# Routed chunks in turns over the experts, and a parameter chain that starts before the ranking

## The chip, the cores and the metric

The kernel runs on one core of a Trainium2 chip. The metric is device time in microseconds (us), from the run's start to its end. Of three runs of the kernel before, the median is 818.79 us (815.72 to 823.59).

## The reference, cut to what matters

Two layers work on 4096 tokens of width 128 (4 batches of 1024). All numbers are float32.

```python
xn = layernorm(x)                                   # layer 0
x  = x + s4d_conv(xn) + moe0(xn)                    # convolution, and 2 of 8 experts per token
xn = layernorm(x)                                   # layer 1
x  = x + attention(xn) + moe1(xn)                   # column softmax, and all 8 experts

# s4d_conv: K[h, l] = 2 Re sum_n Ct[h, n] exp(dtA[h, n] l); y = K * xn by FFT; layernorm(xn + y + xn D) ln_w + ln_b
# moe0:     logits = xn Wg.T; top 2 of 8; softmax over the two
#           out = sum over the two of gate * (silu(xn W1) * (xn W2)) W3          hidden size 341
# moe1:     w = max(softmax(xn Wg + bg) - sigmoid(xn Wt + bt) / 8, 0), normed; sum of w gelu(xn W1 + b1) W2
```

Layer 0's experts are routed: each token goes to two of them, 8192 rows in all.

## The kernel before, in words

**Engines and order.** The program is written engine by engine (PE for matmul, DVE for vector work, ACT for activations, POOL for indirect transfers, SP for DMA issues). Each engine runs its own list in order, and semaphores join the lists. There is no planner: the order in the code is the order of the work.

**Start.** SP loads x in 8 groups of four 128-token tiles. PE turns each group, ACT copies it (`xt_copy`), PE computes the 8 logits per token; DVE takes the moments (`moments0`), ACT a square root (`root0`), DVE refines it (`scale0`), ACT normalises (`normalise0`).

**Ranking.** When all logits are there, DVE finds the two best experts of each token (L1098 to L1114). PE counts and ranks the rows of each expert, and DVE turns ranks into slots (L1124 to L1142): each expert's rows stand in chunks of 512 slots in DRAM (`x_slots`), expert after expert, 23 chunks at most. DVE then writes small tables (L1144 to L1161): the number of chunk pairs, each chunk's expert (`expert_of`), and how many blocks of scatters chunk 0 waits for (`first_blocks`).

**Scatters.** POOL sends 64 indirect transfers (L641), two for each tile, in tile order; after each quarter of the tiles has landed it counts one block (`blocks_done`).

**Parameter chain.** In between, DVE computes the convolution kernel's parameters: an exponential by a polynomial (`expm1_start`, `expm1_rest`, L984 to L1011), phases (L1017 to L1038), the discretisation (L1043 to L1082), angles (L1186 to L1198), powers (L1204 to L1207) and two halves of power tables (`doublings`, L1220 to L1248). ACT gives Tanh, Exp and Sin for it, and copies the spectra of x. PE multiplies the tables (L1917), places the kernel (L1928) and transforms it (L1939). The expert weights of layer 0 pass through at the same time: ACT rounds them (`w0_high`), DVE takes the remainder (`w0_low`, L1167), SP stores both parts (L497), one expert after the other, two buffers.

**Routed stage.** It runs over the used chunks (19 for these inputs). `all_chunks` writes a body for each: eleven bodies in line, a loop of pairs, four bodies in line. A body q works on chunk q and prepares q+1 to q+3. SP issues in body q, in this order: the input rows of chunk q+3 (`x_load`, L517), the third part of the up weights of q+2 (L511), the store of chunk q-1's output (L544), two up-weight parts of q+3, the down weights of q+2 (L514), in bodies 2 to 9 a group of x for the residual (L570), and outside the loop a piece of layer 1's expert weights (`piece_load`, L578), which ACT rounds (`weights_high`) and DVE splits in the next body. Before an expert's weights, SP reads the expert's number from memory into a register:

```python
def expert(q):
    return sp.value_load(expert_of[0:1, bass.ds(q, 1)], min_val=0, max_val=E - 1)
def x_load(q, s):
    sp.dma_start(xc[:, s], x_slots[bass.ds(q * W, W)]...).then_inc(xc_in[s], 16)
...
sp.wait_ge(blocks_done, sp.value_load(first_blocks[0:1, 0:1], min_val=1, max_val=BLOCKS))
x_load(0, 0)
sp.wait_ge(blocks_done, BLOCKS)
x_load(1, 1)
```

PE turns the rows of a chunk (L1948), multiplies the up weights in three passes (L1846 to L1848) and the down weights (L1969); DVE multiplies the two halves of the hidden layer and, between, the spectra with the convolution kernel (L1317 to L1334). Then the convolution is turned back (L2045), and layer 1 follows, which the change leaves as it is.

Of the kernel before, what the change touches and what calls it, by code (L numbers as in the profile page):

```python
# [90 lines left out]
def program(nc, x, state_params, log_dt, skip, ln_w, wg0, w0, lag_row, prefix,  # L91
            dft_fwd, dft_inv, wqk_t, wv, wg1, gate_bias, w1_1, b1, w2_1, b2, out):
    ctx = ExitStack()
    with ctx:
# [23 lines left out]
        first_blocks = sb("first_blocks", [P, 1], mybir.dt.int32)  # L118
# [34 lines left out]
        expert_f = tmp("expert_f", [P, NC])  # L153
        base = tmp("base", [P, 7, NB, HH])
# [3 lines left out]
        tk = tmp("tk", [P, 9 * T * E + 4 * T])  # L158
        wqk_sb = tmp("wqk_sb", [P, 2, P])
        wsmall = tmp("wsmall", [P, GW])  # L160
        prefix_sb = tmp("prefix_sb", [P, 2, T * E + E])
        counts = tmp("counts", [P, 2, P])
# [96 lines left out]
        m1, p1, m2, p2 = (tk[:, 9 * T * E + i * T:9 * T * E + (i + 1) * T] for i in range(4))  # L259
# [22 lines left out]
        blocks_known = sem("blocks_known")  # L282
# [185 lines left out]
        def _(sp):  # L468
# [4 lines left out]
            sp.dma_start(prefix_sb[:], prefix).then_inc(route_in, 16)  # L473
# [31 lines left out]

            def expert(q):
                return sp.value_load(expert_of[0:1, bass.ds(q, 1)], min_val=0, max_val=E - 1)
# [8 lines left out]
            def x_load(q, s):  # L516
                sp.dma_start(xc[:, s], x_slots[bass.ds(q * W, W)].rearrange("(p t) r -> p t r", t=4)).then_inc(xc_in[s], 16)  # L517
# [3 lines left out]
            sp.wait_ge(slots_done, 3)  # L521
# [6 lines left out]
            sp.wait_ge(blocks_known, 1)  # L528
            sp.wait_ge(blocks_done, sp.value_load(first_blocks[0:1, 0:1], min_val=1, max_val=BLOCKS))
            x_load(0, 0)  # L530
            sp.wait_ge(blocks_done, BLOCKS)
            x_load(1, 1)
            sp.wait_ge(khat_mm, M)
            sp.wait_ge(xct_done, 1)
            x_load(2, 0)
# [5 lines left out]
            def y_store(q, s):  # L541
                sp.wait_ge(y_copied, q + 1)
                sp.sem_inc(sp_turn, 1)
                sp.dma_start(y_slots[bass.ds(q * W, W)].rearrange("(p t) h -> p (t h)", t=4), yo[:, s].rearrange("p t h -> p (t h)")  # L544
                             ).then_inc(y_stored[s], 16)

            def chunk_loads(q, k, s, left, turn):
                if turn == TURNS - 2:
                    sp.wait_ge(products_done, PAIR + 2 * STEPS)
                    sp.dma_start(inv, dft_inv).then_inc(inv_in, 16)  # L550
                if left == 3:
                    sp.wait_ge(xct_done, q + 2)
                    x_load(q + 3, 1 - s)
# [130 lines left out]
        def _(act_e):  # L684
# [41 lines left out]
            for g in range(G):  # L726
                xt_copy(g)
                if g == 4:
                    root0(0)
# [4 lines left out]
            copy(counts[:], ps[:, 6, 0:2 * P].rearrange("p (a t) -> p a t", a=2)).then_inc(counts_copied, 1)  # L734
            for g in range(4, G):
                normalise0(g)
            for e in range(2):
                w0_high(e)
            act_e.wait_ge(qk_mm, 1)
# [3 lines left out]
            for n in range(2):  # L743
                spectrum_copy(n)
# [1548 lines left out]
```

## Time and profile before

| what | value |
|---|---|
| runs, median (lowest to highest) | 818.79 us (815.72 to 823.59) |
| profiled execution, its time | 818.68 us |
| its span in the trace | 816.8 us |
| granted TensorE clock, mean share | 0.968 |
| busy: PE, weight load, DVE, ACT, POOL | 92%, 75%, 81%, 66%, 17% |
| chain that ended last: PE, DVE, issue | 79%, 16%, 2% |

The span is the time between the first and the last instruction of the profiled execution. Busy shares are means over all stages: the start, up to about 126 us, is set by DVE and by short products on PE, the routed stage (about 126 to 276 us) and layer 1 by PE. The chain that ended last is followed back from the last instruction to what released each step.

### The profile page before, as it was taken

What the parts mean: (1) busy time and instruction counts of PE and PEld (TensorE: products, weight loads), DVE (VectorE), ACT (ScalarE), POOL (GpSimd) and SP (SyncE); (2) the same over time, 40 slices, a digit from 0 to 9 for tenths busy, and PEclk for the clock granted to TensorE, in tenths of its full rate; (3) what the DMA queues carried; (4) which work ended last, traced back from release to release, by engine and by line L of the source; (5) the groups of instructions that cost most, each with busy time, mean ns of one, the idle gap of its engine ahead of it and who ended that gap; (6) DMA issues with size and microseconds to landing.
All of it is one profiled execution on the core that took longest, in us unless ns stands there. A gap on an engine that the chain in (4) does not pass through costs nothing.

```text
span 816.8 us, 11653 instructions
## 1 busy us (share of the span) xinstructions
PE 753.5 (92%) x3905; PEld 616.6 (75%) x3905; DVE 663.2 (81%) x1572; ACT 540.6 (66%) x926; POOL 141.9 (17%) x138
## 2 busy tenths in 40 slices
PE   9791376999999998989999999999999999999998
PEld 8540365888888646868888888888888887999997
DVE  4689967899937689999899899978777778877775
ACT  3763122344434368878899899889999997665663
POOL 0077771000000254643044000000000000000000
PEclk9996588899999999999999999999999999999999
DMA  9775622689976512413032112112221210000000
GB/s 309 292 259 184 205 88 82 194 269 284 280 220 192 165 39 66 90 31 103 23 102 80 41 39 62 45 44 47 54 46 46 52 26 0 15 14 20 14 21 26
DMA packets 81273, 85.15 MB, mean 104 GB/s; under 512 B 7360, under 2 KB 59840, under 8 KB 80960
## 3 DMA queue, kind: packets, MB, share of 16 engines
q1 hardware_dynamic: 76672, 75.87, 31.0%
q0 software_dynamic: 4096, 8.40, 3.6%
q8 instruction: 30, 0.49, 0.2%
q10 hardware_dynamic: 448, 0.17, 0.1%
q14 instruction: 27, 0.22, 0.1%
HBM read 59.12 MB, written 25.30 MB: 103 GB/s over the span
## 4 chain that ended last, share of the span: by engine, by line
PE 79%; DVE 16%; issue 2%; DMA 1%; ACT 1%; SPq 0%; DVEq 0%
PE ps L1846 20%; PE ps L1847 19%; PE ps L1848 19%; PE ps L1969 6%; PE ps L2045 3%; PE ps L2192 3%; DVE hid_lo L1772 2%; PE ps L1862 2%; PE ps L2219 1%; PE ps L1948 1%; PE ps L1939 1%; PE ps L1868 1%; DMA wraw<-w 1%; DVE xn L1447 1%; DVE wc L1167 1%
## 5 line engine op out<-in xcount | busy, mean ns | idle before, releaser
L1772 DVE TENSOR_TENSOR hid_lo<-hid,hid_hi 128x512 fp32r<-128x512 f32 x256 | 175.8, 688 | 44.6 <-ACT hid_hi L887 41.8
L886 ACT ACTIVATE hid<-ps,b_sb 128x512 f32<-128x512 f32 x256 | 176.7, 690 | 44.7 <-PE ps L1848 25.0
L887 ACT ACTIVATE hid_hi<-ps,b_sb 128x512 fp32r<-128x512 f32 x256 | 174.6, 682 | 0.0
L1846 PE MATMUL ps<-hid_hi,w_lo 128*128 128x512 f32 x256 | 101.4, 396 | 4.4 <-DVE hid_lo L1772 4.2
L1846 PE MATMUL ps<-xt_hi,w_lo 128*128 128x512 f32 x256 | 102.7, 401 | 1.4 <-DVE xn L1439 1.4
L1848 PE MATMUL ps<-hid_hi,w_hi 128*128 128x512 f32 x256 | 100.2, 391 | 0.0
L1848 PE MATMUL ps<-xt_hi,w_hi 128*128 128x512 f32 x256 | 100.1, 391 | 0.0
L1847 PE MATMUL ps<-xt_lo,w_hi 128*128 128x512 f32 x256 | 100.0, 391 | 0.0
L1847 PE MATMUL ps<-hid_lo,w_hi 128*128 128x512 f32 x256 | 99.9, 390 | 0.0
L798 ACT ACTIVATE act<-ps 128x512 f32<-128x512 f32 (+1 forms) x57 | 34.0, 597 | 82.6 <-PE ps L1848 82.6
L664 POOL DMA_INDIRECT u_both<-y_slots,slot x56 | 64.9, 1160 | 86.1 <-DVE hid_lo L1772 70.6
L641 POOL DMA_INDIRECT x_slots<-xn,slot x64 | 67.5, 1055 | 56.7 <-DVE pairs L1150 37.5
L1846 PEld LDWEIGHTS ps<-hid_hi,w_lo 128*128 128x128 f32 x256 | 48.1, 188 | 19.9 <-DVE hid_lo L1772 9.7
L1279 DVE TENSOR_TENSOR hid<-act,ps 128x512 f32<-128x512 f32 (+1 forms) x57 | 39.0, 685 | 27.9 <-ACT act L798 27.2
L1969 PEld LDWEIGHTS ps<-wd,hid 128*128 128x128 f32 (+1 forms) x456 | 57.9, 191 | 5.0 <-DVE hid L1279 1.4
L1969 PE MATMUL ps<-wd,hid 128*128 128x128 f32 (+1 forms) x456 | 59.7, 275 | 1.2 <-DVE hid L1279 1.2
L685 ACT ACTIVATE pt_hi<-ps 128x512 fp32r<-128x512 f32 x64 | 35.0, 598 | 35.3 <-PE ps L2192 35.3
L1846 PEld LDWEIGHTS ps<-xt_hi,w_lo 128*128 128x128 f32 x256 | 48.3, 189 | 11.5 <-DVE xn L1439 1.8
L1846 PE MATMUL ps<-xct_hi,wc 128*128 128x512 f32 (+1 forms) x114 | 50.6, 443 | 6.3 <-issue 4.0
L1848 PEld LDWEIGHTS ps<-xt_hi,w_hi 128*128 128x128 f32 x256 | 48.2, 188 | 10.4
L1848 PEld LDWEIGHTS ps<-hid_hi,w_hi 128*128 128x128 f32 x256 | 48.2, 188 | 10.3
L1847 PEld LDWEIGHTS ps<-hid_lo,w_hi 128*128 128x128 f32 x256 | 48.2, 188 | 9.5
(342 smaller groups left out, 1532.0 us busy)
## 6 DMA issues: line engine op xcount, KB each, us to landing
gate_row<-gates_dram SPq DMA_DIRECT2D x64, 256.0 KB, 4.7
wc<-w_split SPq DMA_DIRECT2D x57, 256.0 KB, 3.6
w_split<-wc SPq DMA_DIRECT2D x8, 768.0 KB, 3.6
x_slots<-prod SPq DMA_DIRECT2D x11, 512.0 KB, 7.2
xc<-x_slots SPq DMA_DIRECT2D x19, 256.0 KB, 4.3
y_slots<-yo SPq DMA_DIRECT2D x19, 256.0 KB, 4.2
wst<-w SPq DMA_DIRECT2D x16, 256.0 KB, 4.4
wd<-w SPq DMA_DIRECT2D x19, 192.0 KB, 2.8
```

Source lines behind the costliest of these rows:

```text
L641: nc.gpsimd.indirect_dma_start(x_slots, bass.IndirectOffsetOnAxis(ap=slot[:, k, t:t + 1], axis=0), rows_of_tile(t), None).then_inc(block_i ...
L664: nc.gpsimd.indirect_dma_start(dst, None, y_slots, rows_of).then_inc(signal, 16)
L685: copy = lambda dst, src: nc.scalar.activation(dst, src, ACT.Copy)
L798: nc.scalar.activation(act[0:f, r], ps[0:f, r], ACT.Silu).then_inc(act_done, 1)
L886: nc.scalar.activation(hid1[:, u % 4], ps[:, u % 4], ACT.Gelu_apprx_tanh, bias=b1_sb[:, u:u + 1])
L887: nc.scalar.activation(hid1_hi[:, u % 4], ps[:, u % 4], ACT.Gelu_apprx_tanh, bias=b1_sb[:, u:u + 1]).then_inc(hid1_done, 1)
L1279: tt(hid[0:f, j], act[0:f, r], ps[0:f, 2 + r], mul).then_inc(hid_done, 1)
L1772: tt(hid1_lo[:, u % 4], hid1[:, u % 4], hid1_hi[:, u % 4].bitcast(F32), sub).then_inc(hid1_lo_done, 1)
L1846: mm(dst, a_lo, b_hi, start=first, stop=False)
L1847: mm(dst, a_hi, b_lo, start=False, stop=False)
L1848: return mm(dst, a_hi, b_hi, start=False, stop=last)
L1969: last = mm(ps[:, 4 + s, tokens], hid[0:f, j, tokens], wd[0:f, s, j * P:(j + 1) * P], start=(j == 0 and t == 0), stop=(j == J0 - 1 and t = ...
```

## The change

It has two parts.

The chunks are worked on in another order. A new table on DVE (`chunk_tables`) gives for each turn the chunk's number (`chunk_at`): all experts' first chunks, then all second ones, then the third ones. A second one (`blocks_at`) gives the number of blocks of scatters that hold the chunk's rows. SP reads the chunk's number from memory for each input load, each output store and ahead of each expert's number; the loads of the first eight turns also read their number of blocks and wait for that many (`x_load_early`); in body 5 SP waits for all blocks.

The parameter chain is moved. On DVE its exponential and the phases come after the moments and ahead of the scaling; the first discretisation takes the place that the exponential's start had; angles come ahead of the rest of the discretisation; the gates and the new chunk table stand between the two halves of the power tables; the last two weight remainders (`w0_low` 6 and 7) come behind the tables. On ACT, Tanh and Exp stand ahead of both square roots, behind the eighth copy; the Sin of the phases is ahead of the spectra, and the order of spectra, Exp, Sin and weight roundings is another. Some buffers share memory. The rest of the diff declares tiles.

```diff
@@ -503,8 +510,11 @@
...
+            def chunk(q):
+                return sp.value_load(chunk_at[0:1, bass.ds(q, 1)], min_val=0, max_val=NC - 1)
             def expert(q):
-                return sp.value_load(expert_of[0:1, bass.ds(q, 1)], min_val=0, max_val=E - 1)
+                return sp.value_load(expert_of[0:1, bass.ds(chunk(q), 1)], min_val=0, max_val=E - 1)
...
@@ -514,25 +524,27 @@
...
             def x_load(q, s):
-                sp.dma_start(xc[:, s], x_slots[bass.ds(q * W, W)].rearrange("(p t) r -> p t r", t=4)).then_inc(xc_in[s], 16)
+                sp.dma_start(xc[:, s], x_slots[bass.ds(chunk(q) * W, W)].rearrange("(p t) r -> p t r", t=4)).then_inc(xc_in[s], 16)
+            def x_load_early(q, s):
+                rows = chunk(q) * W
+                sp.wait_ge(blocks_done, sp.value_load(blocks_at[0:1, q:q + 1], min_val=1, max_val=BLOCKS))
+                sp.dma_start(xc[:, s], x_slots[bass.ds(rows, W)].rearrange("(p t) r -> p t r", t=4)).then_inc(xc_in[s], 16)
...
                 sp.wait_ge(w0_stored[s], 16 * E // 2)
-            sp.wait_ge(slots_done, 3)
+            sp.wait_ge(slots_done, 4)
             for q in range(2):
...
             sp.wait_ge(blanks_out, 16 * -(-NC // 2))
-            sp.wait_ge(blocks_known, 1)
-            sp.wait_ge(blocks_done, sp.value_load(first_blocks[0:1, 0:1], min_val=1, max_val=BLOCKS))
-            x_load(0, 0)
-            sp.wait_ge(blocks_done, BLOCKS)
-            x_load(1, 1)
+            x_load_early(0, 0)
+            x_load_early(1, 1)
             sp.wait_ge(khat_mm, M)
             sp.wait_ge(xct_done, 1)
-            x_load(2, 0)
+            x_load_early(2, 0)
             e2 = expert(2)
...
@@ -541,16 +553,18 @@
...
                 sp.sem_inc(sp_turn, 1)
-                sp.dma_start(y_slots[bass.ds(q * W, W)].rearrange("(p t) h -> p (t h)", t=4), yo[:, s].rearrange("p t h -> p (t h)")
+                sp.dma_start(y_slots[bass.ds(chunk(q) * W, W)].rearrange("(p t) h -> p (t h)", t=4), yo[:, s].rearrange("p t h -> p (t h)")
                              ).then_inc(y_stored[s], 16)
...
                     sp.dma_start(inv, dft_inv).then_inc(inv_in, 16)
+                if is_at(q, 0, E - 3, 0):
+                    sp.wait_ge(blocks_done, BLOCKS)
                 if left == 3:
                     sp.wait_ge(xct_done, q + 2)
-                    x_load(q + 3, 1 - s)
+                    (x_load_early if isinstance(q, int) and q + 3 < E else x_load)(q + 3, 1 - s)
                 if left >= 2:
...
@@ -725,51 +739,44 @@
...
                 xt_copy(g)
-                if g == 4:
-                    root0(0)
+            act_e.wait_ge(decay_done, 1)
+            nc.scalar.activation(ks[:, 5], ks[:, 4], ACT.Tanh, scale=0.5).then_inc(trig_done, 1)
+            nc.scalar.activation(ks[:, 6], ks[:, 4], ACT.Exp).then_inc(trig_done, 1)
+            root0(0)
             root0(1)
...
             act_e.wait_ge(counted, 1)
-            copy(counts[:], ps[:, 6, 0:2 * P].rearrange("p (a t) -> p a t", a=2)).then_inc(counts_copied, 1)
+            copy(counts, ps[:, 6, 0:2 * P].rearrange("p (a t) -> p a t", a=2)).then_inc(counts_copied, 1)
             for g in range(4, G):
...
                 w0_high(e)
+            act_e.wait_ge(phase_done, 1)
+            nc.scalar.activation(ks[:, 7], ks[:, 12], ACT.Sin, scale=TWO_PI).then_inc(trig_done, 1)
+            nc.scalar.activation(ks[:, 8], ks[:, 12], ACT.Sin, scale=TWO_PI / 2).then_inc(trig_done, 1)
             act_e.wait_ge(qk_mm, 1)
...
             copy(wg1_parts[:, 0], wsmall[:]).then_inc(ws_hi_done, 1)
-            for n in range(2):
-                spectrum_copy(n)
-            for n in range(2, 6):
-                spectrum_copy(n)
-            act_e.wait_ge(decay_done, 1)
-            nc.scalar.activation(ks[:, 5], ks[:, 4], ACT.Tanh, scale=0.5).then_inc(trig_done, 1)
-            nc.scalar.activation(ks[:, 6], ks[:, 4], ACT.Exp).then_inc(trig_done, 1)
-            act_e.wait_ge(top2_done, 1)
-            nc.scalar.activation(p2, m2, ACT.Exp).then_inc(top2_exp_done, 1)
-            act_e.wait_ge(phase_done, 1)
-            nc.scalar.activation(ks[:, 7], ks[:, 12], ACT.Sin, scale=TWO_PI).then_inc(trig_done, 1)
-            nc.scalar.activation(ks[:, 8], ks[:, 12], ACT.Sin, scale=TWO_PI / 2).then_inc(trig_done, 1)
-            for n in range(6, 8):
-                spectrum_copy(n)
-            for e in range(2, 4):
-                w0_high(e)
-            for n in range(8, 12):
+            for n in range(4):
                 spectrum_copy(n)
...
             nc.scalar.activation(base[:, 3], base[:, 3], ACT.Exp).then_inc(base_done, 1)
-            for e in range(4, 6):
+            act_e.wait_ge(top2_done, 1)
+            nc.scalar.activation(p2, m2, ACT.Exp).then_inc(top2_exp_done, 1)
+            for n in range(4, 6):
+                spectrum_copy(n)
+            for e in range(2, 4):
                 w0_high(e)
...
             nc.scalar.activation(base[:, 5], base[:, 5], ACT.Square).then_inc(base_done, 1)
-            for n in range(12, 16):
+            for n in range(6, 16):
                 spectrum_copy(n)
-            for e in range(6, E):
+            for e in range(4, E):
                 w0_high(e)
...
@@ -1082,11 +1089,11 @@
...
             stt(wg0_centred[:], ps[:, 4, P:P + E], -1.0 / H, wg0_sb[:], mul, add).then_inc(centred_done, 1)
-            for g in range(5):
-                moments0(g, signal=(g == 3))
+            for g in range(G):
+                moments0(g, signal=(g in (3, G - 1)))
+            expm1_start()
+            phases(expm1_rest())
             scale0(0)
-            for g in range(5, G):
-                moments0(g, signal=(g == G - 1))
             scale0(1)
...
@@ -1112,7 +1119,7 @@
...
             tt(m2, m2, rstd[:], mul).then_inc(top2_done, 1)
-            expm1_start()
+            discretise()
...
@@ -1141,26 +1148,64 @@
...
-            v3 = step.mark(ts(R_(3)[:, 0:1], R_(1)[:, E - 1:E], 0.5, -1.25 - (MIN_PAIRS - 1), mul, add))
-            v2 = step.mark(tt(done, count_up[:, 0:NC].unsqueeze(2).broadcast_to((P, NC, E)),
-                              R_(1).unsqueeze(1).broadcast_to((P, NC, E)), ALU.is_ge))
-            need(v3)
-            v3 = step.mark(ts(R_(3)[:, 0:1], R_(3)[:, 0:1], MAGIC, MAGIC, add, sub))
-            need(v3)
-            nc.vector.tensor_copy(pairs[:], R_(3)[:, 0:1]).then_inc(slots_done, 1)
-            v = step.mark(nc.vector.reduce_sum(expert_f[:], done, AX.X))
-            need(v)
-            ts(expert_of[:], expert_f[:], float(E - 1), None, ALU.min).then_inc(slots_done, 1)
-            reach = R_(2)[:, 0:BLOCKS - 1]
-            v = step.mark(ts(reach, rank[:, T // BLOCKS::T // BLOCKS, 0], float(W), None, ALU.is_lt))
-            need(v)
-            v = step.mark(nc.vector.reduce_sum(R_(2)[:, BLOCKS:BLOCKS + 1], reach, AX.X))
-            need(v)
-            ts(first_blocks[:], R_(2)[:, BLOCKS:BLOCKS + 1], 1.0, None, add).then_inc(blocks_known, 1)
+            def chunk_tables():
+                all_e = lambda a: a.unsqueeze(1).broadcast_to((P, NC, E))
+                each = lambda a: a.unsqueeze(2).broadcast_to((P, NC, E))
+                ids, per_expert = count_up[:, 0:NC], R_(0)
+                scratch = oh1.rearrange("p t e -> p (t e)")[:, 0:NC * E].rearrange("p (q e) -> p q e", e=E)
+                started = k2.rearrange("p t e -> p (t e)")[:, 0:(BLOCKS - 1) * E].rearrange("p (b e) -> p b e", e=E)
+                v3 = step.mark(ts(R_(3)[:, 0:1], R_(1)[:, E - 1:E], 0.5, -1.25 - (MIN_PAIRS - 1), mul, add))
+                v2 = step.mark(tt(done, each(ids), all_e(R_(1)), ALU.is_ge))
+                need(v3)
+                v3 = step.mark(ts(R_(3)[:, 0:1], R_(3)[:, 0:1], MAGIC, MAGIC, add, sub))
+                need(v3)
+                nc.vector.tensor_copy(pairs[:], R_(3)[:, 0:1]).then_inc(slots_done, 1)
+                v1 = step.mark(nc.vector.reduce_sum(expert_f[:], done, AX.X))
+                v2 = step.mark(tt(scratch, done, all_e(per_expert), mul))
+                need(v1)
+                ts(expert_of[:], expert_f[:], float(E - 1), None, ALU.min).then_inc(slots_done, 1)
+                need(v2)
+                v = step.mark(nc.vector.reduce_sum(turn_f[:], scratch, AX.X))
+                need(v)
+                v = step.mark(tt(turn_f[:], ids, turn_f[:], sub))
+                need(v)
+                v = step.mark(tt(scratch, each(turn_f[:]), done, add))
+                need(v)
+                v = step.mark(tt(scratch, scratch, all_e(per_expert), ALU.min))
+                need(v)
+                step.mark(nc.vector.reduce_sum(place_f[:], scratch, AX.X))
+                v = step.mark(tt(turn_f[:], ids, done[:, :, E - 1], mul))
+                need(v)
+                v = step.mark(tt(place_f[:], place_f[:], turn_f[:], ALU.max))
+                need(v)
+                v = step.mark(tt(order_f, place_f[:].unsqueeze(1).broadcast_to((P, NC, NC)),
+                                 ids.unsqueeze(2).broadcast_to((P, NC, NC)), ALU.is_equal))
+                need(v)
+                v = step.mark(tt(picked_f, order_f, ids.unsqueeze(1).broadcast_to((P, NC, NC)), mul))
+                need(v)
+                v = step.mark(nc.vector.reduce_sum(turn_f[:], picked_f, AX.X))
+                need(v)
+                step.mark(nc.vector.tensor_copy(chunk_at[:], turn_f[:]))
+                v = step.mark(ts(place_f[:], ids, float(W), float(W), mul, add))
+                need(v)
+                v = step.mark(nc.vector.memset(blocks_f[:], 1.0))
+                for b in range(1, BLOCKS):
+                    v1 = step.mark(tt(scratch, each(place_f[:]), all_e(rank[:, b * T // BLOCKS]), ALU.is_gt))
+                    need(v1)
+                    v1 = step.mark(nc.vector.reduce_sum(turn_f[:], scratch, AX.X))
+                    need(v1)
+                    v1 = step.mark(tt(turn_f[:], turn_f[:], expert_f[:], sub))
+                    need(v1)
+                    v = step.mark(tt(blocks_f[:], blocks_f[:], turn_f[:], add))
+                    need(v)
+                v = step.mark(ts(blocks_f[:], blocks_f[:], 1.0, float(BLOCKS), ALU.max, ALU.min))
+                need(v)
+                v = step.mark(tt(picked_f, order_f, blocks_f[:].unsqueeze(1).broadcast_to((P, NC, NC)), mul))
+                need(v)
+                v = step.mark(nc.vector.reduce_sum(turn_f[:], picked_f, AX.X))
+                need(v)
+                nc.vector.tensor_copy(blocks_at[:], turn_f[:]).then_inc(slots_done, 1)
...
@@ -1247,26 +1292,24 @@
...
-            s_th = expm1_rest()
             w0_low(0)
             w0_low(1)
-            phases(s_th)
+            angles()
             dve.wait_ge(ws_hi_done, 2)
...
             tt(wg1_parts[:, 1], wsmall[:], wg1_parts[:, 0].bitcast(F32), sub).then_inc(ws_lo_done, 1)
-            discretise()
+            discretise_rest()
             w0_low(2)
             w0_low(3)
-            discretise_rest()
-            angles()
-            gates0()
+            base_powers()
+            doublings(0)
             w0_low(4)
             w0_low(5)
-            base_powers()
-            doublings(0)
+            gates0()
+            chunk_tables()
+            doublings(1)
             w0_low(6)
             w0_low(7)
-            doublings(1)
...
```

## Rows read from the trace of the kernel before

**Rows 1.** Busy time by stretch: us, each engine's busy (instructions), clock, DMA share, GB/s.
```profile
170.00:180.00 10.00, 10.00 (x67) 8.61 (x66) 9.52 (x16) 4.95 (x10) 0.00 (x0) 1.00 0.88 272
```

**Rows 2.** Chain that ended last: start, us, what, for the tables' first multiplication.
```profile
105.54 5.74 PE ps L1917 x64
```

**Rows 3.** Timeline (start, us, engine, line, operation): SP's input loads, PE's first turn.
```profile
107.67 21.25 SPq L517 DMA_DIRECT2D xc<-x_slots  x3
...
139.86 0.34 SPq L517 DMA_DIRECT2D xc<-x_slots  x1
...
126.38 0.66 PE L1948 MATMUL ps<-ident,xc 128*128 128x128 f32 x4 [0.69 <-ACT khat L685]
```

**Rows 4.** Timeline ahead of the ranking: DVE's roots and ranking, ACT's root, a table load.
```profile
16.62 0.25 DVE L948 RECIPROCAL rstd<-rstd 128x16 f32<-128x16 f32 x1 [6.05 <-ACT rstd L696]
...
22.55 0.25 DVE L948 RECIPROCAL rstd<-rstd 128x16 f32<-128x16 f32 x1 [1.09 <-ACT rstd L696]
...
25.44 0.42 DVE L1098 TENSOR_REDUCE tk<-ps 128x32 f32<-128x256 f32 x1 [1.59 <-PE ps L1862]
...
22.22 0.30 ACT L696 ACTIVATE rstd<-mv,eps 128x16 f32<-128x16 f32 x1
...
47.77 1.28 ACT L748 ACT_TABLE_LOAD   x1
```

**Rows 5.** Timeline of DVE after the ranking: where each part of the parameter chain starts.
```profile
40.51 0.22 DVE L1000 TENSOR_SCALAR ks<-ks 128x128 f32<-128x128 f32 x1
...
43.63 1.82 DVE L1167 TENSOR_TENSOR wc<-wraw,wc 128x768 fp32r<-128x768 f32 x2
...
45.37 0.19 DVE L1017 CAST th_hi<-ks 128x64 fp32r<-128x64 f32 x1
...
48.54 0.22 DVE L1043 TENSOR_TENSOR ks<-ks 128x64 f32<-128x64 f32 x1
...
53.03 1.95 DVE L1167 TENSOR_TENSOR wc<-wraw,wc 128x768 fp32r<-128x768 f32 x2 [3.06 <-ACT wc L685]
```

**Rows 6.** Timeline of DVE: operations of the sizes that the new table has.
```profile
39.06 0.34 DVE L1145 TENSOR_TENSOR tk<-consts,route 128x184 f32<-128x184 f32 x1
...
39.94 0.18 DVE L1153 TENSOR_SCALAR expert_of<-expert_f 128x23 int32<-128x23 f32 x1
...
78.77 0.69 DVE L1228 TENSOR_TENSOR half_way<-low,base 128x512 f32<-128x512 f32 x1
```

**Rows 7.** One line's instructions on SP, 163 to 178.4 us: ns min/median/max, first, last.
```profile
L507 SPq TENSOR_LOAD <-expert_of x4: 265/267/279, 165.7 to 175.2; - x4
```

**Rows 8.** Timeline of SP: last weight stores, first down weights, then one body's issues.
```profile
87.10 1.20 SPq L497 DMA_DIRECT2D w_split<-wc  x2
...
100.08 0.33 SPq L514 DMA_DIRECT2D wd<-w  x1
...
163.85 0.33 SPq L514 DMA_DIRECT2D wd<-w  x1
...
165.25 0.43 SPq L517 DMA_DIRECT2D xc<-x_slots  x1
...
166.45 0.34 SPq L511 DMA_DIRECT2D wc<-w_split  x1
...
168.03 2.06 SPq L511 DMA_DIRECT2D wc<-w_split  x2
...
171.09 0.33 SPq L514 DMA_DIRECT2D wd<-w  x1
```

**Rows 9.** Staged weights: SP's issue and ACT's rounding; the page's landing times.
```profile
164.71 0.50 SPq L578 DMA_DIRECT2D wst<-w  x1
...
170.59 0.64 ACT L685 ACTIVATE w_hi<-wst 128x512 fp32r<-128x512 f32 x1
...
wd<-w SPq DMA_DIRECT2D x19, 192.0 KB, 2.8
...
xc<-x_slots SPq DMA_DIRECT2D x19, 256.0 KB, 4.3
```

More of the change, by code:

```diff
@@ L117, in program @@
         pairs = sb("pairs", [P, 1], mybir.dt.int32)
-        first_blocks = sb("first_blocks", [P, 1], mybir.dt.int32)
+        chunk_at = sb("chunk_at", [P, NC], mybir.dt.int32)
+        blocks_at = sb("blocks_at", [P, NC], mybir.dt.int32)
         expert_of = sb("expert_of", [P, NC], mybir.dt.int32)
@@ L153, in program @@
         expert_f = tmp("expert_f", [P, NC])
+        turn_f = tmp("turn_f", [P, NC])
+        place_f = tmp("place_f", [P, NC])
+        blocks_f = tmp("blocks_f", [P, NC])
         base = tmp("base", [P, 7, NB, HH])
@@ L157, in program @@
         half_way = tmp("half_way", [P, 8, HC, LO // 2])
-        tk = tmp("tk", [P, 9 * T * E + 4 * T])
+        tk = tmp("tk", [P, 7 * T * E + NC * NC + 4 * T])
         wqk_sb = tmp("wqk_sb", [P, 2, P])
         wsmall = tmp("wsmall", [P, GW])
-        prefix_sb = tmp("prefix_sb", [P, 2, T * E + E])
-        counts = tmp("counts", [P, 2, P])
+        PREFIX = 2 * (T * E + E)
+        ranks_sb = tmp("ranks_sb", [P, PREFIX + 2 * P])
+        prefix_sb = ranks_sb[:, 0:PREFIX].rearrange("p (a i) -> p a i", a=2)
+        counts = ranks_sb[:, PREFIX:].rearrange("p (a t) -> p a t", a=2)
         before = tmp("before", [P, P])
@@ L258, in program @@
             tk[:, i * T * E:(i + 1) * T * E].rearrange("p (t e) -> p t e", e=E) for i in range(7))
-        m1, p1, m2, p2 = (tk[:, 9 * T * E + i * T:9 * T * E + (i + 1) * T] for i in range(4))
+        m1, p1, m2, p2 = (tk[:, 7 * T * E + NC * NC + i * T:7 * T * E + NC * NC + (i + 1) * T] for i in range(4))
+        squares = lambda a: a.rearrange("p (q c) -> p q c", c=NC)
+        order_f, picked_f = squares(ranks_sb[:, 0:NC * NC]), squares(tk[:, 7 * T * E:7 * T * E + NC * NC])
         ps = ctx.enter_context(nc.psum_tensor("ps", [P, 8, W], F32))
@@ L281, in program @@
         blocks_done = sem("blocks_done")
-        blocks_known = sem("blocks_known")
         ident_done = sem("ident_done")
@@ L472, in _ @@
             sp.dma_start(consts[:], lag_row.partition_broadcast(P)).then_inc(route_in, 16)
-            sp.dma_start(prefix_sb[:], prefix).then_inc(route_in, 16)
+            sp.dma_start(prefix_sb, prefix).then_inc(route_in, 16)
             sp.wait_ge(blank_done, 1)
```

## The prediction

> **What bounds the kernel now.** I read the busy time by stretch first, then the chain that ended last, then the timelines of DVE, ACT and SP for the stage the change touches. In the routed stage TensorE (PE) never stops: 10.00 of 10 us in a full stretch, with DVE at 9.52 and the DMA engines at a share of 0.88 [rows 1]. One chunk takes 7.24 us, the distance of two down-weight loads on SP [rows 8]. Before it, the chain runs through DVE: the position tables for the convolution kernel end at 105.5, PE multiplies them from 105.54 on [rows 2], and the first chunk's inputs are turned at 126.38 [rows 3].
>
> So: what do the waits for scatters cost today? SP issues chunk 0's load at 107.67 and the next two at the end of that row's 21.25 us, about 128.5 [rows 3]. Chunk 0's load is 19 us ahead of its use. Chunk 1's lands 4.3 us after 128.1 [rows 9], about 132.4, and PE has turned it only by 139.86, when the load that waits for this is issued [rows 3]; PE is at chunk 0's products until then. No PE time is lost to the fourth block of scatters. **The shorter waits are worth nothing at this place**, and what is left of the change is work that moves on DVE and ACT and loads that are added on SP.
>
> **Part 1: ACT and DVE ahead of the ranking.** DVE idles 6.05 us there now [rows 4], and the moments of all eight groups, the exponential of the parameters and the phases now run in it. But on ACT a Tanh, an Exp and both square roots come behind the eighth copy, where the second root stands today (22.22, 0.30 us). The activation tables change twice, at 1.28 us each [rows 4]: 22.2 + 1.28 + 0.4 (Tanh and Exp, by the root's own time) + 1.28 + 0.3 = 25.5 for the first root. Then two scalings on DVE end at 28.1; one takes 1.3 us (from 22.55 to 23.85, since the next row starts at 25.44 after 1.59 idle). Ranking starts at 25.44 today [rows 4]; so the ranking, the slots and the scatters come **2.6 us later**. The Trainium skill ("ScalarE: Activation LUTs", Table sets: the hidden batching unit) puts a table load at about 2.7 us; by it, as an estimate, the ranking would be 5.4 us late and the sum 829.8. The row has 1.28 and decides, so this gets no chance of its own.
>
> **Part 2: DVE from the ranking to the tables.** Out of this stretch go [rows 5]: the rest of the exponential (40.51 to 43.63) 3.1; the phases (45.37 to 48.54, less two small remainders) 2.9; the first discretisation (48.54 to 53.03, less its idle 3.06) 1.4, which now fills the wait for the ranks; the idle 3.06 itself, since weights and angles swap places; and the last two weight remainders, 1.8, now behind the tables. Sum 12.3. In comes the chunk table, between the two halves of the tables, nothing beside it. Today's part of it is 1.5 us (about 39.0 to 40.51). The new one has some 36 operations: thirteen on 128x184 at 0.34, five on 128x529, which I put at 0.71 from 128x512 at 0.69, eighteen on 23 columns or one at 0.18 or less [rows 6]: about 4.4 + 3.6 + 3.0 = 11.0, or 9.5 more. Bounds: 7 more (overlapped) to 11. New idle (DVE waits for ACT at the first weights and at the base powers) has no row; between 0 and the 3.06 of today I take 1.1, as ACT has the same work in a tighter order. So 2.6 - 12.3 + 9.5 + 1.1 = **+0.9 us** for the end of the tables, from -3 to +4.
>
> **Part 3: SP before the first chunk.** SP stores the last two weight splits from 87.10 and has issued both chunks' weights at 100.4 [rows 8]: 13.3 us. Those stores now wait for weights that follow the tables: the first at about 107.4, so 120.7, plus one load more for each of two experts and two for chunk 0, 0.6 each with its address, plus addresses: issue at 123.4. It lands 4.3 us later [rows 9], 127.7, where PE asks at 126.38 + 0.9 = 127.3: **+0.4**. A load that was 19 us early now arrives with the DVE chain's end. Bounds 0 and +3 (the stores take longer to land).
>
> **Part 4: SP in the routed stage.** This is the large term. Each body now reads the chunk's number from memory for the input load, for the output store and ahead of both experts: four register loads more. One is 0.27 us for the read [rows 7]. From the input load's issue (165.25, 0.43) to the next one (166.45) lie a whole register load and an address [rows 8]: 0.77; less 0.2 for the address, 0.57. (Bounds 0.4 and 0.77.) The Trainium skill ("DMA: Bandwidth & Descriptors", Latency and other measured facts) gives a floor of about 600 ns for such a read; with it each load would be 0.9 and a body 1.3 us longer than I say, an estimate of 18 us more over fourteen bodies. The row of 0.27 says no, and I give it no chance.
> What does a body of SP take without waits? From 163.85 to 168.03 the issues follow each other; two more weight issues at 0.5 and a wait's registers make 5.3 of the 7.24 [rows 8]. Adding 4 x 0.57 and 0.45 of addresses: **8.05, over the chunk's 7.24 by 0.8**. Counted from one down-weight load to the next, the periods of bodies 1 to 4 also read the block count, 0.6: over by 0.9, 0.9, 1.4, 1.4 (the first two lack the residual's load) = 4.6. Those of bodies 5 to 10: 6 x 0.8 = 4.8. The four of the loop lack two of today's loads and compute addresses today: some 0.3 each = 1.2. SP falls behind by **10.6 us** in sum.
> How much of this do the buffers hide? The tightest consumer is ACT's rounding of a staged expert weight: issued at 164.71, landed 4.3 later, read at 170.59 [rows 9], 1.6 us to spare; behind it stand slack of ACT and DVE. The next is the down weights: issued 163.85, 2.8 to land [rows 9], needed about 1.4 into the body after next: 5.8 to spare. Between 1.6 and 5.8 I take 4, nearer the upper end, because ACT idles half of its time [rows 1]. PE then loses 10.6 - 4 = 6.6, and some 0.4 in the last bodies, which stage weights again: **+7.0** (0 if a load is 0.4; 12 if it is 0.77 and only 1.6 is hidden).
>
> **Waits that are added.** ACT waits for the exponential ahead of its roots, with the normalisation and so the scatters behind it: the price is in part 1, since DVE is done with it by about 19. PE's first half of the table products waits for the third signal of the slots, which now falls inside the chunk table, about 79; DVE's first half ends about 76, so PE loses 3 us there, but it waits for the second half anyhow, and ACT's copies end long before. SP waits for a fourth signal, about 89, and gets to that wait at 114. Body 5 waits for all scatters, about 131, and starts near 180. All four: nothing.
>
> Turning the order of chunks costs no bytes: every chunk loads its weights today as well. From the inputs' own counts (951, 1001, 978, 1056, 1157, 962, 1172, 915 rows for the eight experts; 19 chunks) the first eight turns need 3, 3, 3, 3, 2, 3, 2, 3 of four blocks, all in before they are asked for.
>
> **Sum.** 0.9 + 0.4 + 7.0 = +8.3. The profiled execution took 818.68, the runs' median 818.79, so there is nothing between them: **827.0**.
>
> **Rivals.**
> (a) *SP keeps pace.* The lag is eaten by buffers two chunks deep. For it: SP waits in every body today, and nothing reads a load sooner than 1.6 us after it lands. Against: 0.8 us of lag is not paid back by any later body. It gives 818.7 + 1.3 = 820 (818 to 822).
> (b) *Faster: the parameter chain gets shorter.* Place: DVE between ranks and tables. If the chunk tables overlap (7 more), one table switch hides behind the copies (ranking only 1.4 late) and no idle is added, the tables end 12.3 - 7 - 1.4 = 3.9 earlier, and with SP keeping pace it is 814.8. It decides where tables, late ranking and idle together fall below 12.3. For: DVE is busy without a gap in this stretch, so each us counts. Against: both switches stand in the rows.
> (c) *Much slower.* The staged weights have only their 1.6 us, SP's full lag shows: 1.3 + 9 + up to 3 from the start of SP: 830 to 834.
>
> **Chances.** Forecast 0.58 (823 to 831), (a) 0.22, (b) 0.13, (c) 0.07. The range 816 to 832 leaves out most of (b) and of (c). A measurement of this kernel tells about 1% from no change, 810.6 to 827.0. Half of the forecast's cases lie above it, 0.30, and (c): slower 0.37. Faster by over 1% needs 8 us, twice what (b) pays: 0.06. Within: 0.57.
>
> **What would show it.** Right: in the routed stage SP has hardly a wait left, the distance of two down-weight loads is about 8 us in bodies 2 to 9, PE shows gaps of up to 1 us a body, and ACT waits for staged weights from a DMA; the first multiplication of the tables starts near 106.5; the ranking's first reduction near 28. Wrong: the distance stays 7.24 with SP still waiting for PE (then (a)), the tables end before 103 (then (b)), or chunk 1 of today was late for a reason that I don't see and PE's start of chunk 1 moves by more than the tables do.

## The result, and the profile after

The changed kernel takes 832.0 us, median of 4 runs (831.0 to 833.9), and the kernel before, run beside it, 817.5 (4 runs): a ratio of 1.0147 (95% interval 1.009 to 1.020), **slower** by 14.5 us. The forecast was 827.0, and 832.0 is the top end of its range (816 to 832). The profiled execution took 831.51 us with a span of 829.6.

Cut the span in three: the start, to PE's first turn of chunk 0's inputs; the routed stage, to PE's first multiplication back from the convolution; the rest. Before, these are 126.4, 149.3 and 541.1 us; after, 123.9, 160.5 and 545.2. So the start gained 2.5 us, the routed stage lost 11.1 and the rest 4.1. The start moves by more than its 2.5 from run to run (last section); chunk 0, at the head of the routed stage, takes 12.85 us in both.

The chain that ended last, from the page of after: shares of the span by engine, then the stretch where DMA enters it (start, us, what).

```profile
PE 61%; DVE 16%; SPq 9%; issue 5%; DMA 5%; ACT 3%; POOL 1%; DVEq 0%; ACTq 0%; POOLq 0%
...
102.91 5.92 PE ps L1960 x64
...
190.48 4.86 DMA wst<-w
207.06 5.24 DMA wst<-w
...
278.27 7.22 DMA wst<-w
287.46 3.58 DMA y_slots<-yo
291.92 0.98 POOL gate_row L678
```

SP's queue, in no share worth a line before, now holds 9% and the staged weights' DMA most of 5%. The tables start at 102.91 where [rows 2] had 105.54.

Timeline of SP in after, one body from one down-weight load (L524) to the next, which answers to [rows 8]:

```profile
206.20 0.33 SPq L524 DMA_DIRECT2D wd<-w  x1
206.58 0.44 SPq L584 DMA_DIRECT2D acc<-x  x1
207.06 0.51 SPq L592 DMA_DIRECT2D wst<-w  x1
208.32 0.36 SPq L527 DMA_DIRECT2D xc<-x_slots  x1
210.09 0.36 SPq L521 DMA_DIRECT2D wc<-w_split  x1
211.29 0.36 SPq L556 DMA_DIRECT2D y_slots<-yo  x1
213.29 0.85 SPq L521 DMA_DIRECT2D wc<-w_split  x2
214.34 0.33 SPq L524 DMA_DIRECT2D wd<-w  x1
```

8.14 us instead of 7.24, and nothing in it is a long wait: from 176 to 232 us SP waits 0.7 us in all. The input load follows the staged weight by 0.75 us (207.57 to 208.32), where it followed at once in [rows 8, 9] (165.21 to 165.25): that is the price of one read of the chunk's number, with its register operations and the address made from it.

The reads of the chunk's number in after, on SP (ns min/median/max, first and last start), with the register operations behind them:

```profile
L514 SPq TENSOR_LOAD <-chunk_at x8: 265/268/273, 164.8 to 178.3; - x8
L514 SPq FUSED_REGOPS  x8: 147/147/152, 165.0 to 178.6; - x8
```

What ACT waited for in after's routed stage (us in total, times, longest), and behind it the second row's counterpart in before:

```profile
ACT act L805 <- PE ps L1891: 65.6, 42, 6.3
ACT w_hi L699 <- DMA wst<-w: 31.3, 10, 4.1
...
ACT w_hi L685 <- DMA wst<-w: 0.4, 1, 0.4
```

What PE waited for in the same stage of after, two rows of it:

```profile
PE ps L1889 <- DVE hid L1322: 3.3, 4, 1.3
...
PE ps L2012 <- DMA wd<-w: 1.1, 3, 0.5
```

DVE's product waits in its turn for ACT (25.5 of its 25.8 us of idle time on the page of after), which stands at the staged weights. Three stretches of after, in the columns of [rows 1]:

```profile
170.00:180.00 10.00, 10.00 (x66) 8.70 (x65) 7.71 (x13) 4.32 (x9) 0.00 (x0) 1.00 0.72 231
220.00:230.00 10.00, 9.63 (x59) 7.75 (x57) 7.47 (x12) 3.86 (x8) 0.00 (x0) 1.00 0.75 248
230.00:240.00 10.00, 8.89 (x54) 7.62 (x55) 4.03 (x6) 4.07 (x8) 0.00 (x0) 1.00 0.66 187
```

From 170 to 180 us PE is still full, as in [rows 1]: the buffers are being eaten. By 230 it is not: ACT waits for weights that SP asked for too late, and PE behind it. From chunk 1's first turn to the end of the stage PE idles 10.7 us where it idled 4.1 before; the other 4.5 us of the loss lie in stretches that the profile counts as busy, and no run here splits them.

### The profile page after: what moved, and what is told of

Read it like the earlier page. It is cut to its first block, busy times and chain, and to the rows that moved or that the text cites. A ratio compares the mean times of both kernels' runs of the same rounds, so it can differ in the third digit from the quotient of the medians.

```text
span 829.6 us, 12013 instructions
## 1 busy us (share of the span) xinstructions
PE 756.3 (91%) x3905; PEld 615.2 (74%) x3905; DVE 671.1 (81%) x1599; ACT 538.3 (65%) x925; POOL 145.2 (17%) x138
## 4 chain that ended last, share of the span: by engine, by line
PE 61%; DVE 16%; SPq 9%; issue 5%; DMA 5%; ACT 3%; POOL 1%; DVEq 0%; ACTq 0%; POOLq 0%
PE ps L1889 17%; PE ps L1890 16%; PE ps L1891 16%; PE ps L2235 3%; DMA wst<-w 3%; SPq L514 3%; SPq L521 2%; DVE hid_lo L1815 2%; SPq L517 2%; DVE xn L1490 1%; PE ps L2262 1%; PE ps L1905 1%; PE ps L1982 1%; POOL gate_row L678 1%; DMA wraw<-w 1%
## 5 line engine op out<-in xcount | busy, mean ns | idle before, releaser
L655 POOL DMA_INDIRECT x_slots<-xn,slot x64 | 70.4, 1100 | 55.6 <-DVE slot L1149 36.4
L1322 DVE TENSOR_TENSOR hid<-act,ps 128x512 f32<-128x512 f32 (+1 forms) x57 | 38.8, 681 | 25.8 <-ACT act L805 25.5
```

What stands on the lines that cost most here:

```text
L655: nc.gpsimd.indirect_dma_start(x_slots, bass.IndirectOffsetOnAxis(ap=slot[:, k, t:t + 1], axis=0), rows_of_tile(t), None).then_inc(block_i ...
L1322: tt(hid[0:f, j], act[0:f, r], ps[0:f, 2 + r], mul).then_inc(hid_done, 1)
```

## The experiments

Each run's span is cut in the same three stretches; the stretches and the span are those of the one profiled execution, times are medians of 4 to 10 runs, and ratios are to the kernel before, run beside it.

| kernel | start | routed | of it, from chunk 1 | rest | span | time | ratio (95%) |
|---|---|---|---|---|---|---|---|
| before | 126.4 | 149.3 | 136.5 | 541.1 | 816.8 | 817.5 | |
| after | 123.9 | 160.5 | 147.6 | 545.2 | 829.6 | 832.0 | 1.015 (1.009 to 1.020) |
| number not read | 123.6 | 149.2 | 136.5 | 541.1 | 813.9 | 819.7 | 0.998 (0.994 to 1.002) |
| number read, order of before | 128.2 | 157.3 | 146.1 | 543.7 | 829.2 | 835.2 | 1.021 (1.013 to 1.029) |
| two reads, order of before | 132.2 | 150.2 | 136.5 | 541.2 | 823.6 | 818.0 | 0.998 (0.994 to 1.002) |
| expert by turn | 128.5 | 147.7 | 136.5 | 541.2 | 817.4 | 821.2 | 1.003 (0.999 to 1.007) |
| output first | 126.3 | 160.6 | 147.8 | 541.2 | 828.0 | 830.2 | 1.014 (1.007 to 1.021) |
| small tables | 113.9 | 154.6 | 135.3 | 541.1 | 809.6 | 811.4 | 0.990 (0.985 to 0.994) |
| one swap | 121.1 | 149.3 | 136.4 | 541.3 | 811.7 | 812.4 | 0.992 (0.988 to 0.996) |
| swap later | 120.0 | 147.7 | 136.4 | 541.1 | 808.8 | 810.2 | 0.988 (0.981 to 0.995) |
| small tables again | 117.6 | 153.3 | 134.5 | 541.2 | 812.0 | 812.7 | 0.990 (0.984 to 0.995) |

The start differs by several us between runs of one kernel, and so does the time that chunk 0 takes (11.3 to 13.7 us; the last section has both beside the granted clock). So the stretches behind them carry the argument: from PE's first turn of chunk 1 on, and the rest. The two kernels with small tables have a late chunk 1, told below.

### The number not read

```diff
 def chunk(q):
-    return sp.value_load(chunk_at[0:1, bass.ds(q, 1)], ...)
+    return q
...
-x_load_early(0, 0)
-x_load_early(1, 1)
+sp.wait_ge(blocks_done, sp.value_load(blocks_at[0:1, 0:1], ...))
+x_load(0, 0)
+sp.wait_ge(blocks_done, BLOCKS)
+x_load(1, 1)
```

> The changed kernel with the chunks in their natural order: SP reads no chunk number, all four blocks are awaited before chunk 1, and everything on DVE and ACT, the long chunk table included, stays as changed. Theory (SP's extra reads are the whole loss of the routed stage): the distance of two down-weight loads falls back to 7.24 us, the routed stage from 160.5 to about 149.3 us, the last y stores come within a us of PE's last product again, and what is left is the earlier end of the tables: 817.5 - 2.5 = 815 us (813 to 818). Rival A (the order itself costs: expert weights come in other turns, loads collide): 825 us or more, with PE gaps still behind staged weights. Rival B (the moved work on ACT and DVE costs something later): routed stage back to 149 us but 820 us or more.

The distance of two down-weight loads is 7.22 to 7.25 us in bodies 2 to 14, the routed stage is back at 149.2, the rest at 541.1. Reads or order: one of them is all of the loss, and the work moved on DVE and ACT costs nothing in these stretches. The time missed the 815 that was expected (813 to 818): it is 819.7, a ratio of 0.998 with no difference from 1 shown. The profiled execution, with its early start, was the fastest of ten.

### The number read in the order of before

The kernel before, with a table 0, 1, 2, ... and after's reads of it:

```diff
 def expert(q):
-    return sp.value_load(expert_of[0:1, bass.ds(q, 1)], ...)
+    return sp.value_load(expert_of[0:1, bass.ds(chunk(q), 1)], ...)
...
-    sp.dma_start(xc[:, s], x_slots[bass.ds(q * W, W)]...
+    sp.dma_start(xc[:, s], x_slots[bass.ds(chunk(q) * W, W)]...
```

(and likewise for the output's store).

> The kernel before, with its own order of chunks and its own parameter chain; only SP takes the chunk's number from a table in memory that holds 0, 1, 2, ... (one more DVE operation writes it), for the input load, the output store and ahead of both experts: four register loads more in a body. Theory (reads alone): a body of SP takes 7.9 to 8.3 us, the routed stage is 8 to 11 us longer (the block counts of bodies 1 to 4 are not read here, some 2 us of lag less than in the change), the last y stores come late as well: 10 to 14 us more than before, 828 to 831 us. Rival (the order, or loads that collide because of it, had a part): 1 to 6 us more, 818 to 824 us.

Periods (from one down-weight load to the next) of 8.12 to 8.53 us in bodies 4 to 10, 9.6 us more from chunk 1 to the end of the routed stage and 2.6 more in the rest; the time is 835, ratio 1.021, above what was expected. No chunk and no weight goes another way than before: the **reads alone** make a loss of this size.

### Two reads

The same without the read ahead of the experts.

> As the run with four reads on the kernel before, but only the input load and the output store read the chunk's number; the two experts are looked up with the chunk's place directly, as before. Theory (SP's time per body against the chunk's 7.24 us decides, a threshold): a body takes 8.1 - 1.3 = 6.8 us of SP without waits, under 7.24, so within 2 us of before. Rival (each read costs PE the same whatever SP's slack, so half of the loss of four): 5 to 7 us more than before.

The periods are 7.21 to 7.26 us in bodies 2 to 10, the stretch from chunk 1 on is 136.5 as before, the ratio 0.998. Four reads cost 9.6 us there, two cost nothing: a threshold, not a price per read. What SP waits for PE and DVE between 160 and 240 us shows the budget: 20.5 us in the kernel before, 6.8 with two reads, 0.8 with four. This kernel and the next leave out the same two reads, those of the chunk's number ahead of the experts; that leaving out the other two would do as well follows from SP's time, and no run shows it.

### The expert by turn

The changed kernel, its order kept, with one table more from DVE:

```diff
-    return sp.value_load(expert_of[0:1, bass.ds(chunk(q), 1)], ...)
+    return sp.value_load(expert_at[0:1, bass.ds(q, 1)], ...)
...
+v = step.mark(tt(picked_f, order_f, expert_f[:].unsqueeze(1).broadcast_to((P, NC, NC)), mul))
...
+v = step.mark(nc.vector.reduce_sum(turn_f[:], picked_f, AX.X))
...
+step.mark(ts(expert_at[:], turn_f[:], float(E - 1), None, ALU.min))
```

> The changed kernel with its whole order of chunks and its waits; DVE writes one table more, the expert of each turn (three operations more, two of 128x529, some 1.6 us), so that SP looks an expert up in one read instead of two: two register loads fewer in a body. Theory (the order is free once SP's body fits into 7.24 us): a body takes 8.15 - 2 x 0.77 = 6.6 us without waits, the routed stage falls from 160.4 to 149 to 150 us, the stretch behind it from 545.3 to 541.3 us, and the start is 1.6 us later: 816 to 819 us. Rival (turned order itself costs PE in the routed stage): routed stage of 153 us or more, 822 us or more.

Routed stage 147.7 (136.5 from chunk 1 on, as before), rest 541.2; 821.2 us, ratio 1.003: the theory's stretches, but its total, 816 to 819, is missed by 2 us. The turned order is free once SP's body fits, and here worth nothing either, as the prediction had it for the shorter waits. The same two stretches as above, of this kernel:

```profile
170.00:180.00 10.00, 10.00 (x66) 8.61 (x65) 9.50 (x16) 4.89 (x9) 0.00 (x0) 1.00 0.88 269
220.00:230.00 10.00, 10.00 (x66) 8.63 (x65) 6.78 (x11) 4.37 (x8) 0.00 (x0) 1.00 0.82 243
```

### Output first

The changed kernel; on ACT the last output's copy ahead of the last staged weight:

```diff
-    if turn:
+    if turn and left:
         weights_high(turn - 1)
...
 output(final_chunk, half, 0)
+weights_high(TURNS - 2)
```

> The changed kernel; only on ACT, in the last body of the routed stage, the copy of the last chunk's output goes ahead of the rounding of the staged expert weight that is now late (3.10 us of wait for a DMA at 285.5). Theory (the last y store is late because that copy stands behind a late staged weight): the last y store is issued near 285.5 instead of 287.5, the gathers for the next layer start 2 us earlier, the whole is 2 us shorter: 830 us. Rival (the last store lands late for SP's own reasons, or the staged weights bound the next layer's start): gathers at most 0.5 us earlier, 832 us.

ACT at the end of after's routed stage (start, us, engine, line, operation, idle before it):

```profile
285.52 0.63 ACT L699 ACTIVATE w_hi<-wst 128x512 fp32r<-128x512 f32 x1 [3.10 <-DMA wst<-w]
286.05 0.58 ACT L699 ACTIVATE yo<-ps 128x512 f32<-128x512 f32 x1
```

ACT at the same place in this kernel:

```profile
287.13 0.60 ACT L699 ACTIVATE yo<-ps 128x512 f32<-128x512 f32 x1 [2.23 <-PE ps L2013]
287.62 0.62 ACT L699 ACTIVATE w_hi<-wst 128x512 fp32r<-128x512 f32 x1
```

In after the copy waits for a DMA behind another buffer's weight; here it waits for PE alone. The routed stage is as long as in after (160.6), and the rest falls from 545.2 to 541.2, the value before. Counted from PE's first multiplication back, the gathers start 4.7 us later here (286.85 to 291.50) and 7.5 in after (284.38 to 291.92). So the 4.1 us lost behind the routed stage come back when this one wait goes. Not all of a delay of the gathers costs time: in the kernel whose number is not read they start 5.3 us behind PE's multiplication back (272.79 to 278.08), and the rest is 541.1 all the same. In the whole time the gain is not shown: 830.2 us is a ratio of 1.014 to before, where after's is 1.015, and the profiled start was 2.3 us later this time.

### Small tables, one swap

First the changed kernel without its order: natural order on SP, and on DVE three small tables of before in place of the long one.

> The changed kernel without its order at all: natural order on SP as in the first run of this call, and the long chunk table of 11.3 us on DVE put back to the three small tables of before (1.5 us), at the same place. What stays is the parameter chain ahead of the ranking. Theory: the position tables end near 93 us (102.9 - 9.8), chunk 0's inputs are turned near 114 us if its blocks of scatters and its load are in by then, and then chunk 1, whose load waits for all four blocks (landing near 131 us), is late for PE by about 5 us: 815 - 10 + 5 = 810 us (804 to 814). Rival A (the scatters bound the start: chunk 0's load too comes late): 814 us or more. Rival B (nothing is late next): 805 us.

As expected: 811.4 us, ratio 0.990 (0.985 to 0.994). The moved parameter chain alone **gains 1%**. The tables' last multiplication starts at 98.5 us (108.6 in after). What is late next is chunk 1: SP issues its load at 130.5, behind the fourth block. One line of its trace, PE's turning of inputs and what it sat idle for:

```profile
L1946 PE MATMUL ps<-ident,xc x16: 271/301/476, 113.9 to 148.0; 128*128 128x128 f32 x16
its engine sat idle before it (us, times) until:
  DMA xc<-x_slots: 6.2, 1
```

Here the wait that the change shortens, worth nothing before, leaves PE idle for 6.2 us. So a version with natural order but one swap: turn 1 takes expert 1's first chunk (the cut is against the kernel with the small tables).

```diff
+if isinstance(q, int) and 1 <= q <= 3:
+    return sp.value_load(chunk_at[0:1, q:q + 1], min_val=1, max_val=3)
 return q
...
 x_load(0, 0)
-sp.wait_ge(blocks_done, BLOCKS)
-x_load(1, 1)
+rows = chunk(1) * W
+sp.wait_ge(blocks_done, sp.value_load(blocks_at[0:1, 1:2], ...))
+sp.dma_start(xc[:, 1], x_slots[bass.ds(rows, W)]...
...
+sp.wait_ge(blocks_done, BLOCKS)
 x_load(2, 0)
```

> A version that keeps what paid: natural order, three small tables, the parameter chain ahead of the ranking, and of the new order one swap only. Turn 1 takes expert 1's first chunk (its number is expert 0's count of chunks) and that chunk's place in the order takes chunk 1; SP reads a chunk's number for turns 1 to 3 alone and waits for that chunk's own blocks (three of four). Some 14 more DVE operations of 0.18 us or less. Theory: the version without the swap turns chunk 0 at 113.9 us and chunk 1 at 133.2, where chunk 0's turn plus the 12.7 us of the kernel before would be 126.6; the load no longer waits for the fourth block, so 6.5 us less: span 803, time about 805 us. Rival (SP's reads in the first bodies or the scatters themselves hold chunk 1 or 2): 808 to 811 us.

Missed: 812.4. Chunk 1 follows chunk 0 by 12.85 us instead of 19.3, and the routed stage is 149.3; but chunk 0 itself came at 121.15. Then the same with the swap's DVE operations behind the last weights (`swap_table()` after `w0_low(7)`), and on the same chip the small tables once more:

> The version with one swap, its 14 small DVE operations moved behind the last two weight remainders, where only SP waits for them. In its last profile chunk 1 followed chunk 0 by 12.75 us as hoped, but chunk 0 was turned at 121.1 us, because TensorE had 0.50 to 0.76 of its clock from 90 to 120 us (0.64 to 1.00 in the version without the swap). Theory (that clock differs from run to run and was chance): lowest runs at 803 to 805 us, median 807 to 810, below the version without the swap. Rival (chunk 0's start is always that late with the swap, or the gap saved at chunk 1 is lost elsewhere): median within 2 us of the version without the swap, lowest run 807.

> The version without the order (natural order, three small tables, parameter chain ahead of the ranking) once more, beside the one with the swap on the same chip. Both theories: 811 us (809 to 817); its chunk 1 is turned at 133 us or later, whatever the clock at the start.

810.2 (805.7 to 817.4) against 812.7 (810.1 to 814.1), whose chunk 1 is turned at 136.4: between the theory (810 at most, lowest run 803 to 805) and the rival (within 2 us of the other). With the swap the idle for a DMA is gone from the line:

```profile
L1980 PE MATMUL ps<-ident,xc x16: 270/272/328, 120.0 to 147.3; 128*128 128x128 f32 x16
its engine sat idle before it (us, times) until:
  ACT khat L698: 0.7, 1
```

From PE's first turn to the end this kernel takes 688.8 us and the one without the swap 694.4; of these 5.6 the medians show 2.5, with intervals that overlap. Against the kernel before its ratio is 0.988 (0.981 to 0.995), the lowest median here. Whether chunk 0's late start with the swap is chance stays open: both profiles with it had it, at 121.15 and 119.97 us, where the two without it had 113.91 and 117.60.

## Why the prediction was right and wrong

**Right.** The bound, the place of the loss and its mechanism: in bodies 5 to 10 SP's period is 8.14 to 8.44 us (8.05 forecast), with hardly a wait; before, SP's waits from 160 to 240 us are 1.9 us a body, which leaves 5.4 of 7.24 for its work (5.3 forecast); the chunk table takes 11.3 us, from 74.08 to 85.38 (11.0); the shorter waits bring nothing in this kernel; the turned order costs no time. SP ahead of chunk 0 costs nothing (0.4 forecast): its load is out at 118.96, the loads of its line land within 2.5 to 4.1 us, and PE, which starts at 123.93, had waited for ACT (`khat`, 0.69 us) and not for it.

The size was wrong: +8.3 forecast, +14.5 measured, outside the forecast's own 823 to 831. That 832.0 still lies in the range is luck: its upper end took in a part of rival (c), and the sum did not lead there. What the sum had too small was part 4 (11.1 for 7.0), what it lacked a step behind it (4.1); parts 1 to 3 were 1.4 too high.

**Part 1 failed in size, and partly by a rule I had at hand.** I charged ACT two table switches. There is one ahead of the roots (timeline of ACT in after):

```profile
3.13 1.28 ACT L699 ACT_TABLE_LOAD   x1 [3.13 <-issue]
...
19.93 0.25 ACT L743 ACTIVATE ks<-ks 128x64 f32<-128x64 f32 x1
20.07 0.25 ACT L744 ACTIVATE ks<-ks 128x64 f32<-128x64 f32 x1
20.34 1.28 ACT L710 ACT_TABLE_LOAD   x1
21.63 0.51 ACT L710 ACTIVATE rstd<-mv,eps 128x16 f32<-128x16 f32 x2
```

Tanh and Exp run with the tables that the copies had. The Trainium skill says as much ("ScalarE: Activation LUTs", Table sets: the hidden batching unit: exp and tanh share a set, and copy is in every set). The trace agrees: between 3.13 and 20.34 us no table is loaded. I had read that section for its price and not for its sets. The rest of the sign is PE's pace in the first microseconds: the second group's four turns take 0.63 us in after and 1.08 before. (The clock column reads 1.00 in both from 6 to 8 us; from 10 to 15 us it reads 1.00 before and 0.50 in after, where such a group takes 1.09 in both. At the start the durations decide, not that column.) So after's ranking starts at 24.39 us, earlier than in [rows 4]. With the copies at the pace of before, in the output-first run (eighth copy at 21.68 us, 21.73 before), it starts at

```profile
26.64 0.42 DVE L1106 TENSOR_REDUCE tk<-ps 128x32 f32<-128x256 f32 x1
```

That is 1.2 us later than 25.44, not 2.6: one switch of 1.28. In that run the tables start at 105.43 (105.54 before) and chunk 0 is turned at 126.25 (126.38). So parts 1 to 3 come to **-0.1 us** in this pair of profiles, where I had +1.3.

**Part 4's lag was too small; what the buffers hide was right.** The lag is how far SP's stream falls behind the chunks. Measured over 7.24, the periods of bodies 1 to 4 sum to 5.8 us (4.6 forecast), 5 to 10 to 5.8 (4.8), the four of the loop to 3.0 (1.2), the next one 0.8 (0.4): 15.4 instead of 11.0. PE lost 11.1, so 4.3 were hidden, where I took 4. The mis-sized term is SP's time beyond the plain body: the four bodies of the loop, which I let off with 0.3 each, fell behind by 0.75 each, the largest part (1.8); bodies 1 to 4, which read a block count too, by 0.3 each more than I had; bodies 5 to 10 by 0.2. A read with its address took 0.75 us at the input load (above), where I had 0.57 and 0.11. The Trainium skill ("DMA: Bandwidth & Descriptors", Latency and other measured facts) has a floor of about 600 ns for such a read; the read's own row is 0.268 us and does not agree, though all that comes with it does cost more than that.

The staged weight's 4.3 us to landing was the input load's row in [rows 9]; its own is 4.4 on the page of before and 4.6 in after, which changes nothing. That ACT's staged weights are what eats the buffers first is read from its waits above; no run moves them alone.

**A step was missing: what stands behind the late stream.** The last staged weights were late too, ACT stood at one of them with the last output's copy behind it, and gathers and layer 1 waited for that store: +4.1 us. I followed the staged weights to PE and not to ACT's own queue at the stage's end.

The sum with these sizes: -0.1 + 11.1 + 4.1 = +15.1; the medians differ by 14.5, the two profiled spans, with after's early start, by 12.8. Rival (c) gave this time (830 to 834), for another reason: it let the buffers hide only 1.6 us of my lag. Rival (a), SP keeps pace, is what two reads do. Rival (b) was wrong for this change, but its mechanism is in it: without the long table the parameter chain gains 1%.

## What to carry to other kernels

An engine that only issues has a budget as well: add up its body without waits against the period of the bound engine, and count a register load at its whole price, with its register operations and the address made from it. Below the period an addition is free, above it every body pays, and buffers only delay the bill. When a stream falls late, follow it to the end of the stage, to whatever stands in the same queue behind its last item.

## What the runs showed of the hardware

At the start TensorE's granted clock differs between runs of one program, and work bound by PE moves with it. The kernel with small tables was profiled twice: PE's last 32 products before chunk 0 take 7.17 us in one run, at a granted clock of 1.00 (106.0 to 113.5 us), and 8.86 in the other, at 0.81 (108.0 to 117.2). Chunk 0, from its first turn to chunk 1's, takes 11.27 us at 1.00 (the expert by turn), 12.85 at 0.87 (before) and 13.72 at 0.75 (two reads). PE's timeline with the small tables, first run, from 100.03 us on:

```profile
100.03 4.88 PE L1926 MATMUL ps<-prod,place 32*128 32x256 f32 x32 [1.22 <-issue]
106.05 7.17 PE L1937 MATMUL ps<-half_way,acc 128*128 128x256 f32 x32 [1.14 <-ACT half_way L694]
113.91 0.66 PE L1946 MATMUL ps<-ident,xc 128*128 128x128 f32 x4 [0.69 <-ACT khat L694]
```

The same multiplications in another program, that with the swap behind the weights, also from 100.03 us on:

```profile
100.03 8.37 PE L1960 MATMUL ps<-prod,place 32*128 32x256 f32 x32 [1.22 <-issue]
109.54 9.74 PE L1971 MATMUL ps<-half_way,acc 128*128 128x256 f32 x32 [1.14 <-ACT half_way L698]
119.97 0.66 PE L1980 MATMUL ps<-ident,xc 128*128 128x128 f32 x4 [0.69 <-ACT khat L698]
```

Six us between two starts that are equal to that point; from 90 to 100 us the granted clock is 0.64 and 0.62. Two stretches of the first, in the columns of [rows 1], the granted clock behind POOL's count:

```profile
100.00:110.00 10.00, 8.83 (x50) 7.65 (x51) 5.09 (x10) 2.94 (x4) 7.87 (x8) 1.00 0.80 261
110.00:120.00 10.00, 7.14 (x29) 5.45 (x29) 7.19 (x23) 4.28 (x7) 7.87 (x8) 0.88 0.28 79
```

The same stretches of the second:

```profile
100.00:110.00 10.00, 8.83 (x33) 7.25 (x34) 6.88 (x12) 2.15 (x2) 7.57 (x9) 0.56 0.80 263
110.00:120.00 10.00, 9.31 (x33) 7.34 (x32) 1.49 (x5) 2.39 (x4) 7.62 (x8) 0.76 0.35 105
```

1.00 is 2.4 GHz and 0.50 is 1.2. Why it rises at 100 us in the one and later in the other, no run here shows. The runs of the kernel before, 814 to 829 us over all chips, spread by more than that; a single trace's start therefore says little to within 6 us, and the stretch behind the routed stage, in the kernels where no output is late, agrees to 0.2 us (541.1 to 541.3).
